# x1 rows read back earlier, beta folded into gamma and the clip bounds, and two more evacuations on ScalarE

## What was changed

The first weights (w1, dl, A, B) and the high and low parts of the state h now lie in memory that is reused as `late_rows`, 13 more places for rows of x1: 25 in all, six of them free after the last B product and seven after the last state product. ln_gamma and ln_beta are multiplied by beta once; the clip bounds get the same factor; `finish` then is a plain addition in place of a multiply-and-add. ScalarE evacuates batches 2, 3, 7, 10, 13, 16, 19, 22, 25 and 28.

```diff
-        R1 = 12
+        R1 = 12 + W_ROWS + H_ROWS          # 6 and 7
-        EVAC_ON_ACT = [2, 3] + list(range(7, B - 3, 4))
+        EVAC_ON_ACT = [2, 3] + list(range(7, B - 2, 3))
@@ sync: loads of x1
+            first_h = KEPT + 2 + W_ROWS
+            sp.wait_ge(p_B, HD * B)
+            load_x1(KEPT + 2)
+            load_x1(KEPT + 3)
             sp.wait_ge(g_hlo, HD * B)
             sp.wait_ge(a_hhi, HD * B)
-            for s in range(2, KEPT):
+            for s in list(range(2, KEPT)) + list(range(KEPT + 4, first_h)):
+                load_x1(s)
+            sp.wait_ge(p_ssm, CD * B)
+            for s in range(first_h, first_h + H_ROWS):
                 load_x1(s)
@@ quantise_ffn (VectorE, once, in the first step)
+                affine = cols[:, col_at["ln_gamma"]:col_at["ln_gamma"] + 2 * CD]
+                dve.tensor_scalar(scaled[:, :], affine, scal[:, 3:4], None, ALU.mult).then_inc(v_scaled, 1)
@@ evacuate (both engines)
-                    ... scale=col("ln_gamma", c), bias=col("ln_beta", c)
+                    ... scale=scaled[:, c:c + 1], bias=scaled[:, CD + c:CD + c + 1]
@@ clip bounds
-            dve.tensor_scalar(scal[:, 6:7], hb[:, 5, 0:1], CLIP / QB, None, ALU.mult)
-            dve.tensor_scalar(scal[:, 7:8], hb[:, 5, 0:1], -CLIP / QB, None, ALU.mult)
+            dve.tensor_scalar(scal[:, 6:7], hb[:, 5, 0:1], CLIP / QB, scal[:, 3:4], ALU.mult, ALU.mult)
+            dve.tensor_scalar(scal[:, 7:8], hb[:, 5, 0:1], -CLIP / QB, scal[:, 3:4], ALU.mult, ALU.mult)
@@ finish
-                    dve.scalar_tensor_tensor(out=x1_rows, in0=src.rearrange("p (t d) -> p t d", t=2),
-                                             scalar=scal[:, 3:4], in1=x1_rows, op0=ALU.mult, op1=ALU.add)
+                    dve.tensor_tensor(x1_rows, x1_rows, src.rearrange("p (t d) -> p t d", t=2), ALU.add)
```

More of the change, by code:

```diff
@@ L79, in build, with sb_early @@
                  ("w3", CD, D)]
-        w_hi = {n: sb(f"{n}_hi", [P, k, o], F32R) for n, k, o in NAMES}
-        w_lo = {n: sb(f"{n}_lo", [P, k, o], F32R) for n, k, o in NAMES}
+        FRONT = ("w1", "dl", "A", "B")
+        W_ROWS, H_ROWS = 6, 7
+        with ExitStack() as early:
+            def sb_early(name, shape):
+                return early.enter_context(nc.sbuf_tensor(name, shape, F32R))
+            w_hi = {n: sb_early(f"{n}_hi", [P, k, o]) for n, k, o in NAMES if n in FRONT}
+            w_lo = {n: sb_early(f"{n}_lo", [P, k, o]) for n, k, o in NAMES if n in FRONT}
+            h_hi = sb_early("h_hi", [P, 2, HD, L])
+            h_lo = sb_early("h_lo", [P, 2, HD, L])
+        front_words = 2 * sum(k * o for n, k, o in NAMES if n in FRONT)
+        late_rows = sb("late_rows", [P, front_words + 4 * HD * L])
+        for n, k, o in NAMES:
+            if n not in FRONT:
+                w_hi[n], w_lo[n] = sb(f"{n}_hi", [P, k, o], F32R), sb(f"{n}_lo", [P, k, o], F32R)
         wq = sb("wq", [P, CD, D], F32R)
@@ L93, in build @@
         scal = sb("scal", [P, 16])
+        scaled = sb("scaled", [P, 2 * CD])
         ext = sb("ext", [P, 2, D])
@@ L117, in build @@
         softp, delta, cumul, gated, hsum = temp(0), temp(1), temp(2), temp(3), temp(4)
-        h_hi = sb("h_hi", [P, 2, HD, L], F32R)
-        h_lo = sb("h_lo", [P, 2, HD, L], F32R)
         s_buf = sb("s_buf", [P, CD, L])
@@ L158, in build @@
         x1_in += [rows(temps[:, k * TT * XW:(k + 1) * TT * XW]) for k in range(4)]
-        x1_in += [x1[:, 0, :, :], x1[:, 1, :, :], rows(x_res_row[:, :])]
+        x1_in += [x1[:, 0, :, :], x1[:, 1, :, :]]
+        x1_in += [rows(late_rows[:, k * TT * XW:(k + 1) * TT * XW]) for k in range(W_ROWS)]
+        x1_in += [rows(late_rows[:, front_words + k * TT * XW:front_words + (k + 1) * TT * XW]) for k in range(H_ROWS)]
+        x1_in += [rows(x_res_row[:, :])]
         x1_in += [rows(runs[:, k * TT * XW:(k + 1) * TT * XW]) for k in range(2)] + [rows(x1n_row[:, :])]
@@ L179, in build @@
         d_xT = [sem(f"d_xT{r}") for r in range(2)]
-        v_xT = sem("v_xT")
+        v_xT, v_scaled = sem("v_xT"), sem("v_scaled")
         d_w = {n: sem(f"d_w_{n}") for n, _, _ in NAMES}
@@ L353, in _ @@
                     load_x1(1)
+            first_h = KEPT + 2 + W_ROWS
+            sp.wait_ge(p_B, HD * B)
+            load_x1(KEPT + 2)
+            load_x1(KEPT + 3)
             sp.wait_ge(g_hlo, HD * B)
             sp.wait_ge(a_hhi, HD * B)
-            for s in range(2, KEPT):
+            for s in list(range(2, KEPT)) + list(range(KEPT + 4, first_h)):
+                load_x1(s)
+            sp.wait_ge(p_ssm, CD * B)
+            for s in range(first_h, first_h + H_ROWS):
                 load_x1(s)
             sp.wait_ge(v_x1, 2 * B)
-            load_x1(8)
+            load_x1(R1 - 4)
             sp.wait_ge(v_reduced, 2)
-            load_x1(9)
-            load_x1(10)
+            load_x1(R1 - 3)
+            load_x1(R1 - 2)
             sp.wait_ge(q_T, CD * (KEPT + 2))
-            load_x1(11)
+            load_x1(R1 - 1)
             for s in range(B):
@@ L721, in evacuate @@
                         act.wait_ge(g_zlo, CD * B)
-                    act.activation(xc[s % NV][:, c, :], hb[:, 2 * (s % 2) + c, :], ACT.Identity, scale=col("ln_gamma", c),
-                                   bias=col("ln_beta", c)).then_inc(q_evac_a, 1)
+                    act.activation(xc[s % NV][:, c, :], hb[:, 2 * (s % 2) + c, :], ACT.Identity,
+                                   scale=scaled[:, c:c + 1], bias=scaled[:, CD + c:CD + c + 1]).then_inc(q_evac_a, 1)
             def split_hi(s):
@@ L792, in _ @@
             run_steps(step, act)
+            act.wait_ge(v_scaled, 1)
             evacuate(2)
@@ L1094, in evacuate @@
                         dve.wait_ge(p_mix, 2 * B)
-                    dve.tensor_scalar(xc[s % NV][:, c, :], hb[:, 2 * (s % 2) + c, :], col("ln_gamma", c), col("ln_beta", c),
-                                      ALU.mult, ALU.add).then_inc(q_evac_v, 1)
+                    dve.tensor_scalar(xc[s % NV][:, c, :], hb[:, 2 * (s % 2) + c, :], scaled[:, c:c + 1],
+                                      scaled[:, CD + c:CD + c + 1], ALU.mult, ALU.add).then_inc(q_evac_v, 1)
             run_steps(step, dve, between=lambda: reduce_running(1))
@@ L1122, in _ @@
             dve.wait_ge(p_small, 3)
-            dve.tensor_scalar(scal[:, 6:7], hb[:, 5, 0:1], CLIP / QB, None, ALU.mult).then_inc(v_chain, 1)
-            dve.tensor_scalar(scal[:, 7:8], hb[:, 5, 0:1], -CLIP / QB, None, ALU.mult).then_inc(v_chain, 1)
+            dve.tensor_scalar(scal[:, 6:7], hb[:, 5, 0:1], CLIP / QB, scal[:, 3:4], ALU.mult, ALU.mult).then_inc(v_chain, 1)
+            dve.tensor_scalar(scal[:, 7:8], hb[:, 5, 0:1], -CLIP / QB, scal[:, 3:4], ALU.mult, ALU.mult).then_inc(v_chain, 1)
             def clip(s):
@@ L1140, in finish @@
                     x1_rows = x1_in[s % R1][:, 2 * half:2 * half + 2, 0:D]
-                    dve.scalar_tensor_tensor(out=x1_rows, in0=src.rearrange("p (t d) -> p t d", t=2),
-                                             scalar=scal[:, 3:4], in1=x1_rows, op0=ALU.mult, op1=ALU.add).then_inc(q_fin, 1)
+                    dve.tensor_tensor(x1_rows, x1_rows, src.rearrange("p (t d) -> p t d", t=2), ALU.add).then_inc(q_fin, 1)
             dve.wait_ge(v_chain, 4)
```

## What the kernel has to compute

```python
# x: (32, 512, 256); all float32
x1 = x + attn_ref(layernorm(x))       # projections, causal scans, gates: stage one
xl = layernorm(x1)                     # and the second norm, inside ffn_ref:
xn = (xl - mu) * rsqrt(var + 1e-3) * ln_gamma + ln_beta
beta = mean(abs(weight))
w_q = clip(round(weight / (beta + 1e-5)), -1, 1)
gamma = max(abs(xn))                   # over the whole tensor: a barrier
xq = clip(xn * 128 / gamma, -128 + 1e-5, 128 - 1e-5)
out = x1 + einsum('bsd,du->bsu', xq, w_q) * (gamma * beta / 128)
```

## Where the time went without the edit

| what | value |
|---|---|
| median of the timed runs | 1299.88 us |
| profiled execution: its own time, and its span | 1298.69 us, 1296.9 us |
| busy shares of the span: PE, DVE, ACT, POOL | 94%, 97%, 72%, 42% |
| DVE busy in 1190 to 1270 us, out of 80 us | 80.0 us |
| ACT busy in the same 80 us, by stretches of 20 us | 17.50, 17.78, 18.35, 17.35 us |
| PE busy in the same 80 us, by stretches of 20 us | 15.55, 15.86, 15.04, 15.28 us |
| DMA share in the same stretches | 0.94, 0.86, 0.88, 0.65 |
| first clip of stage two starts, last finish ends | 1169.86 us, 1293.16 us |

### Profiler output for the unedited kernel

The page is one execution under the profiler, slowest core; times in us unless marked ns, Lnnn a source line. Parts: engine busy times, 40 slices in busy tenths (PEclk is TensorE's granted clock), DMA queues, the critical chain, the costliest instruction groups (busy, mean ns, idle before and its releaser), DMA issues. The chain is left out here.

```text
span 1296.9 us, 20059 instructions
## 1 busy us (share of the span) xinstructions
PE 1215.7 (94%) x6029; PEld 1012.5 (78%) x6029; DVE 1254.2 (97%) x2031; ACT 937.3 (72%) x1560; POOL 540.6 (42%) x520
## 2 busy tenths in 40 slices
PE   3899999999999999999999999999999999967776
PEld 2688888888888888888888888888888888757775
DVE  6989999999999999999999999999999999979998
ACT  5667777777777777777777777777777776657884
POOL 1234434434443444334433434444444433326666
PEclk8899999999999999999999999999999999988999
DMA  6212122222212222212112212212222111134884
GB/s 174 70 33 66 50 62 62 62 61 62 65 49 65 65 65 65 65 50 63 53 60 62 61 62 61 64 53 61 65 65 65 49 46 53 39 125 160 281 261 162
DMA packets 103718, 102.47 MB, mean 79 GB/s; under 512 B 12288, under 2 KB 95232, under 8 KB 103680
## 3 DMA queue, kind: packets, MB, share of 16 engines
q1 hardware_dynamic: 103680, 102.02, 26.0%
HBM read 53.09 MB, written 32.63 MB: 66 GB/s over the span
## 5 line engine op out<-in xcount | busy, mean ns | idle before, releaser
L1201 POOL TENSOR_TENSOR h_lo<-temps,h_hi 128x512 fp32r<-128x512 f32 x128 | 216.5, 1701 | 229.1 <-ACT h_hi L616 229.1
L1209 POOL TENSOR_TENSOR z_lo<-z_buf,z_hi 128x512 fp32r<-128x512 f32 x64 | 82.0, 1300 | 226.9 <-ACT z_hi L683 226.9
L896 DVE TENSOR_TENSOR_SCAN temps<-temps 128x512 f32<-128x512 f32 x128 | 165.7, 1295 | 0.1
L916 DVE TENSOR_TENSOR_SCAN temps<-temps 128x512 f32<-128x512 f32 x128 | 154.8, 1209 | 0.0
L608 ACT ACTIVATE temps<-temps 128x512 f32<-128x512 f32 x128 | 80.6, 630 | 62.3 <-DVE temps L896 59.4
L602 ACT ACTIVATE temps<-temps 128x512 f32<-128x512 f32 x128 | 77.0, 627 | 63.9 <-DVE temps L871 63.7
L384 PE MATMUL hidden_banks<-xs_hi,dl_hi 128*128 128x512 f32 x256 | 102.2, 399 | 12.6 <-DVE xs_lo L972 11.0
L1187 POOL TENSOR_SCALAR x_tmp<-x_mv 128x4 f32<-128x4 f32 x32 | 27.4, 856 | 201.0 <-DVE x_mv L1012 201.0
L450 PE MATMUL misc_banks<-h_hi,C_hi 128*128 128x512 f32 x256 | 103.5, 404 | 5.5 <-POOL h_lo L1201 5.5
L616 ACT ACTIVATE h_hi<-temps 128x512 fp32r<-128x512 f32 x128 | 77.0, 624 | 36.3 <-DVE temps L916 36.3
L386 PE MATMUL hidden_banks<-xs_hi,dl_lo 128*128 128x512 f32 x256 | 102.2, 399 | 0.0
(11 more groups left out here) (205 smaller groups left out, 3820.8 us busy)
## 6 DMA issues: line engine op xcount, KB each, us to landing
x_in<-x SPq DMA_DIRECT2D x128, 128.0 KB, 2.6
x_res<-x SPq DMA_DIRECT2D x32, 512.0 KB, 3.5
xn<-x_in SPq DMA_DIRECT2D x496, 32.0 KB, 1.9
x_scratch<-x SPq DMA_DIRECT2D x30, 516.0 KB, 2.7
temps<-x_scratch SPq DMA_DIRECT2D x12, 516.0 KB, 4.9
out<-temps SPq DMA_DIRECT2D x12, 512.0 KB, 4.0
out<-x SPq DMA_DIRECT2D x6, 512.0 KB, 3.2
runs<-x_scratch SPq DMA_DIRECT2D x4, 516.0 KB, 4.5
```

Of the source, the lines that this page charges most:

```text
L896: dve.tensor_tensor_scan(out=cumul[:, j % 2, :], data0=delta[:, j % 2, :], data1=delta[:, j % 2, :], initial=0.0, op0=ALU.add, op1=ALU.byp ...
L916: dve.tensor_tensor_scan(out=hsum[:, j % 2, :], data0=gated[:, j % 2, :], data1=gated[:, j % 2, :], initial=0.0, op0=ALU.add, op1=ALU.bypa ...
L1201: pool.tensor_tensor(h_lo[:, r, j, :], hsum[:, j % 2, :], h_hi[:, r, j, :].bitcast(F32), ALU.subtract).then_inc(g_hlo, 1)
L1209: pool.tensor_tensor(z_lo[:, m, :], z_buf[:, m, :], z_hi[:, m, :].bitcast(F32), ALU.subtract).then_inc(g_zlo, 1)
```

## Forecast, written ahead of the run

VectorE's work per batch was taken to set stage two's pace. Prefetch zero, finish 3.3 us and two evacuations about 0.8 us summed to about -4.1 us: 1295.8 us, range 1291.8 to 1299.8 us.

## On the chip

Run time stayed within half a per cent, up by 0.24%.

The changed kernel takes 1302.4 us (median of 10 runs, 1300.39 to 1304.63) against 1299.32 us for the kernel before (10 runs, 1297.64 to 1300.19). The ratio is 1.0024, with a 95% interval of 1.0014 to 1.0034: slower by 3.1 us.

A forecast was written before the change was run, and what follows sets the result against it.

The forecast's parts named there:

- stage one at nothing: Whole kernel: the change acts in stage two, the last 123 us; no term was given for stage one.
- the gain of stage two: Stage two's loop: 3.3 us from the finish and about 0.8 us from two evacuations, sum about -4.1 us.
- The places for more rows of x1: Stage two's loads: 13 added places get zero, ScalarE not seen waiting for x1; only the load order could hurt.
- The shorter finish: VectorE, stage two: addition for multiply-and-add saves 77 ns, 64 of them 4.9 us; two thirds kept, 3.3 us.
- The skipped evacuation: VectorE, stage two: each skip worth some 0.3 to 0.5 us, not 1.44; about 0.8 us for two.
- runs at half pace: VectorE's clip, stage two: arriving early it meets GpSimd making the previous low part; clip pair 2.15 us against 1.00.
- The rival of the forecast: Stage two: ScalarE's high parts late, VectorE waits, 0.1 us a batch lost, 1303 us; slower by over 0.2% had chance 0.09.

The follow-up runs named there:

- the fold alone and nothing moved: Kernel before with scaled gamma, beta and bounds and plain addition in finish, scaled columns in four unused columns of scal; 1299.29 us against 1299.53, ratio 0.9996.
- the kernels with nothing moved: Kernel before, and it with only ScalarE's evacuations changed, or beta folded using unused columns of scal, with or without every third evacuation; steps 34.649 to 34.656 us.

## Afterwards

### Why the prediction was wrong

**The main cause of the measured 3.1 us is where the tensors lie, not what they do.** Taking the shift of 32 bytes back out of the whole change takes about 2 of the 3.1 us away (each kernel against runs of the kernel before made beside it). The new 16-byte tensor for the scaled gamma and beta pushes everything behind it 32 bytes on. An unused tensor of 32 bytes, put in the kernel before with nothing else changed, made it slower by the ratio 1.0024 (1.0014 to 1.0034). That this is the figure of the whole change too is chance, since the change has other gains and losses. The whole change with those four columns put into free columns of an existing tensor took 1300.56 against 1299.06 us, 1.0007 (0.9998 to 1.0016). With their streamed operand at an odd multiple of 32 bytes, the first-stage products of xn start every 233.3 ns in place of 229.0 (392 ns each in the records in place of 388), in the whole change as with the unused tensor, and those of xs every 233.5 ns in place of 231.1. TensorE was already busy 99.4% of 200 to 600 us, and stage one's time per batch went from 34.652 to 34.746 us with the unused tensor, 2.6 us over 28 batches. The forecast placed the change in stage two and left stage one at nothing, without a reason beyond that (the diff has only one tiny multiplication there). That is one of the two steps that failed.

**The other, and by size the larger, is the gain of stage two.** The forecast had 3.3 us for the shorter finish and 0.8 us for the evacuations, 4.1 us in all. With both of them and no tensor moved, the kernel took 1299.91 us against 1299.06, 1.0008 (0.9999 to 1.0017): no gain. In the trace, the stretch from the fourth clip to the twenty-ninth went from 96.13 to 96.71 us, the sum of +1.3 us for two more skipped evacuations and -0.7 us for the finish, each measured alone.

**The places for more rows of x1 gave nothing, as forecast, but were not free.** With them alone the kernel took 1300.93 against 1299.62 us (1.0008 with an interval that holds 1). The DMA share from 1230 to 1250 us fell from 0.88 to 0.44 in the changed kernel, and the stretch from the fourth clip to the twenty-ninth stayed at 96.13 us with the places alone. But the new order of tensors made a batch of stage one 34.712 us, with the products of xn at their old 388 ns: TensorE waited a little longer for the low part of the state. In the whole change this and the 32 bytes do not add up: 34.709 us with both. Two things fit that, neither tried alone. In the changed kernel the high part of the state lies ahead of the new tensor and is not shifted (byte 45184 of a partition, a multiple of 64), so fewer products are slowed. And TensorE, slowed by the shift, no longer waits for the state (0.9 us idle there from 200 to 1000 us, 5.9 without the 32 bytes).

**The shorter finish: the saving on VectorE was nearly right, the share kept was wrong.** The forecast had 77 ns an instruction and kept 3.3 of 4.9 us, two thirds, a share read from no row. Measured were 63 ns (738 to 675), some 4 us. With the fold alone and nothing moved, the kernel took 1299.29 against 1299.53 us, within the noise, and its trace keeps 0.7 us. The reason is a chain that the forecast saw and underrated. A clip feeds ScalarE's high part (from 0.6 us after the clip's start), that feeds GpSimd's two subtractions (1.4 us after the clip's start until 3.9 us after it, 1211.93 for the clip at 1208.00), and the next clip does not end until 0.28 us after them. At its usual 530 ns it can start 3.68 us after the one before, and VectorE's clip, finish and evacuation fill just that: 0.92, 1.32 and 1.44 us by the starts. Whatever VectorE saves in between, the clip spends waiting for GpSimd: pairs of 1.00 us became 1.12, and a cycle of four batches stayed at 15.38 us against 15.37.

**The skipped evacuation: the sign was wrong.** The forecast read one gap without an evacuation, at the end of the loop, as 3.40 against 3.68 us, and made each skipped one worth 0.3 to 0.5 us. But in the middle of the loop the gap after that one takes 4.60 us, which the end of the loop does not show, since no evacuation follows there. A skipped evacuation makes two clip pairs slow: 2.09 and 1.84 us by the starts in place of 0.92 each. It saves 1.44 and costs 2.09, 0.65 us the worse. With the evacuations moved to every third batch and nothing else, the kernel took 1300.82 us against 1299.62, and the stretch from the fourth clip to the twenty-ninth 97.44 us against 96.13. With the six later ones given back to VectorE, it took 1295.98 us, 0.9972 (0.9963 to 0.9981): the busiest engine got 8.6 us more of its own work, and the kernel ran 3.6 us faster. The forecast also said that a clip that meets GpSimd "runs at half pace". The clip is not slowed but held: single ones take 530 ns or up to 1.6 us, and the slow pair from 1213.91 us ended 0.28 us behind GpSimd's. The Trainium skill, "SBUF — State Buffer", section "SBUF: two separate sides", says how: some VectorE instructions and GpSimd's share a port pair, whoever is first holds it for the whole instruction, and the other is blocked. With that the trace agrees: up to 1508 ns before and 1606 after in place of 530, and a fixed 0.27 to 0.29 us from the end of GpSimd's record to the end of the held clip. Only that fixed part lets a clip that started 0.26 us before GpSimd's end (1211.67 and 1211.93 us) take its usual time.

**The rival of the forecast** was that ScalarE, with more evacuations, would come late and cost 3 us. ScalarE did not: from 1190 to 1270 us VectorE never waited for it in the trace after, and ScalarE waited for VectorE's clips, 0.6 us at a time, though it was busy 18.35 of each 20 us between 1210 and 1250. The time came near the rival's by another way.

**What stays open.** Why 32 bytes slow a product by 4 ns is not known, and that it is the address's remainder by 64 is only what all ten profiles fit: seven have the product of xn_hi at a median of 388 or 389 ns with the operand at a multiple of 64, three at 392 ns with it at an odd multiple of 32. No other shift was tried. Why the new order of tensors lengthens the step was not isolated. Of the 3.15 us before the first clip in the profiled executions, 1.8 us arose in the first 148 us, where TensorE's granted clock is not yet at its upper level of 2.4 GHz throughout (from 60 to 80 us 0.96 of it on the mean before and 0.91 after, 1.00 from 80 us on in both). The first running maximum came between 145.8 and 150.5 us over all ten profiles, among the kernels with nothing moved between 145.8 and 149.0, so this part can't be put down to the change by one profile each. By the time per batch of stage one alone the 32 bytes would cost the whole change 0.5 us (34.709 against 34.691 over 28 batches), while the medians say about 2. The stretch from the fourth clip to the twenty-ninth differs by 0.1 us only, so the rest lies before 148 us or at the ends of stage two, where single profiles scatter, and is not explained.

### What to carry to other kernels

Before saving work on a busy engine, ask whether the next instruction on it can run then. If that one is held while another engine works on the last result, as the clip here, time saved in between is spent waiting, and work put in between costs nothing until it fills the wait. An added scratch tensor is not free either: put a few new columns into the unused end of an existing tensor, as was done here, and compare the duration of an untouched product in both traces (388 against 392 ns here) before you explain a small difference by the edit.

### What the runs showed of the hardware

A 128x512 float32r product whose streamed operand lies at an odd multiple of 32 bytes of the partition took 392 ns in the records in place of 388, in all 92 records of one line, and by the starts 233.3 ns in place of 229.0, with the same weights at the same place and a granted clock of 1.00. 32 unused bytes made this 1300 us kernel 3.4 us slower. And VectorE at 100% busy was not the limit that it seemed to be: the time for which a clip is held beside GpSimd's subtraction counts as busy, which lengthened 16 of 32 clip pairs to over 1.5 us before and 20 after. Instructions of VectorE that read PSUM were not held in the same trace, 731 to 754 ns each for the finish.
